# A two-layer graph transformer on one core: tile 0's layer between counted tiles, and norm, token mixing and projections as one stage

### What does this kernel compute?

```
edge_index = stack([src, dst]);  deg = max(segment_sum(1, dst), 1)
xn = layernorm(x)
# first layer, graph part
neigh = segment_sum(xn[src], dst) / deg
h = layernorm(xn @ W_self.T + neigh @ W_neigh.T + bias) * gamma + beta
# first layer, mixing part
V, T = xn @ W_v.T, xn @ W_theta.T
x = x + h + mean(V) + xn @ (T.T @ V) / (n sqrt(d))
# first layer, memory part: 8 heads, best 8 of 256 x 256 keys
x = x + sum_k relu(xn2 . w_down[i_k]) * softmax(scores)_k * w_up[i_k]      (xn2 = layernorm(x))
xn = layernorm(x)
# second layer: edge attention needs Q, K, V = xn @ W_qkv.T + b
# second layer: token mixing
q = softmax(q, features of a head);  k = softmax(k, tokens)
context = k v per head;  mixed = (context^T q) @ w_out.T + b_out
x = x + edge_attention + mixed
x = x + expert_ffn(layernorm(x))            (8 experts, 2 of them for each token)
```

### Which lines change?

Four things change.

In stage 1 the layer of tile 0 is worked out on the way. After the first count ScalarE copies the counts to cnt_f as well; PE turns them in three pieces between counts 1 to 3, adds up the neighbours after count 3, turns them after count 4, and makes the first layer after count 6; own, h_sum and cnt_f (by then tile 1's counts) are kept for stage 2. The two PSUM banks of psT alternate over sixteen numbered results (bank). A count no longer clears its PSUM with zeros: its first pass, written out ahead of the loop, starts with start=True; the loop's least number of passes becomes two. The sum over nodes becomes four products with one column instead of one with 512.

In stage 2 the neighbours' work of tile 0 is gone from the start; that of tile 1 moves behind the first scores; SyncE's first load of counts is tile 2's, and eye2 and rdeg stand behind DVE's next_rows.

Stages 3 to 5 become one, stage_tokens: the norm is made inside the loop of queries and values; then keys and projections alternate, with the turning of the exponents in between; then the last projections alternate with the turned contexts and mix; the mixed products come last. transposed_norm, stage_token_mix and stage_projections go, and two of the three barriers. ScalarE's logarithms start after the fifth projection (index 4). There is one buffer of full and of parts instead of two.

The diff, cut to its core:

```
 stage_prepare, DVE
-            dve.tensor_scalar(many_u[:, :], bounds_f[:, 3, :], 1.0, 1.0, ALU.max, ALU.add)
+            dve.tensor_scalar(many_u[:, :], bounds_f[:, 3, :], 3.0, 1.0, ALU.max, ALU.add)
+            for t in range(NT):
+                one_hots(t, t % 2)
+                if t == 2:
+                    first_degrees()
+                elif t == 6:
+                    add_mean()
 stage_prepare, ScalarE (after counts(0))
+            act.activation(cnt_f[:, :], C2[0][:, 0:NP], ACT.Copy).then_inc(s["cnt_f"], 1)
+            keep_product(0, 0)
+            keep_turned(1, own)
+            counts(1)
+            keep_piece(2, 0)
+            keep_piece(3, 1)
+            keep_product(4, 1)
...
 stage_prepare, PE
-                mm = pe.matmul(psT[:, 1, :], ones[:, :], x, start=t == 0, stop=t == NT - 1)
+                for m in range(KC):
+                    mm = pe.matmul(psT[:, 1, m:m + 1], x[:, m * P:(m + 1) * P], ones[:, 0:1], start=t == 0 and m == 0, ...)
...
-                for a, n in CHUNKS:
-                    pe.matmul(C2[b][:, a:a + n], zero[:, 0:P], zero[:, 0:n], start=True, stop=True, skip_group_check=True)
-                with pe.Fori(0, many) as i:
+                for j in range(4):
+                    pe.wait_ge(s[f"hot{b}"], before * 4 + (j + 1))
+                    for a, n in CHUNKS:
+                        mm = pe.matmul(C2[b][:, a:a + n], hot_dst[:, b, j, :], hot_src[:, b, j, a:a + n], start=j == 0, ...)
+                    mm.then_inc(s[f"hot_free{b}"], 1)
+                with pe.Fori(1, many) as i:
...
+            def bank(n):
+                if n < 2:
+                    pe.wait_ge(s["flipped"], 3)
+                elif n - 2 < MEAN:
+                    pe.wait_ge(s["kept"], n - 1)
+                elif n - 2 == MEAN:
+                    pe.wait_ge(s["added"], 1)
+                else:
+                    pe.wait_ge(s["kept"], n - 2)
+                return psT[:, n % 2, :]
...
             count(0)
+            product(0, 0)
+            turn(1, c.xn_rows(0))
+            count(1)
+            piece(2, 0)
+            piece(3, 1)
+            product(4, 1)
+            count(2)
+            piece(5, 2)
+            product(6, 2)
+            count(3)
+            neighbours(7)
+            count(4)
+            product(8, 3)
+            turn(9, near)
+            count(5)
+            mean(10)
+            product(11, 4)
+            count(6)
+            first_layer(12)
+            count(7)
+            product(13, 5)
+            count(8)
+            product(14, 6)
+            product(15, 7)
+            count(9)
 stage_layer0, PE
-            turn_own(pe, 0)
-            for g in range(3):
-                turn_counts(pe, 0, g)
-            neighbours(pe, 0, 0, NT)
-            turn_near(pe, 0)
             mixed(pe, 0)
-            from_near(pe, 0)
             for g in range(3):
                 turn_counts(pe, 1, g)
-            neighbours(pe, 1, 0, NT)
             turn_rows(pe, 0)
...
             scores(pe, 0)
             for b in range(2):
                 project(pe, 1, b)
+            neighbours(pe, 1, 0, NT)
             turn_own(pe, 1)
-            turn_near(pe, 1)
             scores(pe, 1)
             for b in range(2):
                 project(pe, 2, b)
+            turn_near(pe, 1)
             mixed(pe, 1)
             from_near(pe, 1)
 stage_tokens (new), PE
+            def turn(t):
+                pe.wait_ge(s["rows"], t + 1)
+                if t >= 2:
+                    pe.wait_ge(s["xout"], t - 1)
+                for k in range(KC):
+                    mm = pe.transpose(psX[:, t % 2, k * P:(k + 1) * P], rows[:, t % 2, k * P:(k + 1) * P], c.ident[:, :])
+                mm.then_inc(s["turned"], 1)
...
+            turn(0)
+            turn(1)
             for t in range(NT):
+                queries(t)
+                if t + 2 < NT:
+                    turn(t + 2)
+                values(t)
+            pe.wait_ge(s["xout"], NT)
+            for g in range(3):
+                keys(0, g)
+            for m in range(PAIRS):
+                for g in range(3):
+                    project(m, g, 1)
+                    turn_keys(m, g)
+                for g in range(3):
+                    if m + 1 < PAIRS:
+                        keys(m + 1, g)
+                    else:
+                        project(PAIRS, g, 0)
+                    if g == 0:
+                        contexts(m)
+            project(5, 0, 1)
+            turn_context(0)
...
+            mixing(2)
+            mixing(3)
+            for t in range(NT):
+                mixed(t)
 stage_tokens (new), DVE
+            for t in range(NT):
+                dve.wait_ge(s["q"], t + 1)
                 dve.tensor_reduce(qmax[:, :], heads(psW[:, t % 2, :]), AX, ALU.max)
...                                ALU.subtract).then_inc(s["qd"], 1)
+                if t + 2 < NT:
+                    turn_next(t + 2)
+                dve.wait_ge(s["qexp"], t + 1)
...
+                dve.wait_ge(s["v"], t + 1)
+                dve.tensor_tensor(v[:, t, :], psW[:, 2 + t % 2, :], bv[:, :], ALU.add).then_inc(s["vout"], 1)
...
+            for t in range(NT):
+                add_mixed(t)
+                if 5 + t < NT:
+                    unlinked(5 + t)
 stage_tokens (new), ScalarE and SyncE, last part
+            whole(7, 1)
+            keep_mix(2)
+            keep_mix(3)
+            for t in range(5, NT):
+                log(t)
...
+            for t in range(5, NT):
+                save_log(t)          (which then loads the counts of tile t + 2)
```

More of the change, by code:

```diff
@@ new lines, in product, with mean @@
+            def product(n, i):
+                to = bank(n)
+                left, right, m = (gram, wv, KC - 1 - i) if i < KC else (wth, m1, i - KC)
+                pe.wait_ge(s["w"], 48)
+                for k in range(KC):
+                    mm = pe.matmul(to, left[:, k, m * P:(m + 1) * P], right[:, k, :], start=k == 0, stop=k == KC - 1)
+                mm.then_inc(s["made"], 1)
+            def mean(n):
+                to = bank(n)
+                pe.wait_ge(s["xbar"], KC)
+                for k in range(KC):
+                    mm = pe.matmul(to, xbar[:, k, :], wv[:, k, :], start=k == 0, stop=k == KC - 1)
+                mm.then_inc(s["made"], 1)
@@ new lines, in piece, with turn @@
+            def piece(n, g):
+                to = bank(n)
+                pe.wait_ge(s["cnt_f"], 1)
+                for a in range(4 * g, min(4 * g + 4, NT)):
+                    mm = pe.transpose(to[:, a % 4 * P:(a % 4 + 1) * P], cnt_f[:, a * P:(a + 1) * P], c.ident[:, :])
+                mm.then_inc(s["made"], 1)
+            def turn(n, rows):
+                to = bank(n)
+                for k in range(KC):
+                    mm = pe.transpose(to[:, k * P:(k + 1) * P], rows[:, k * P:(k + 1) * P], c.ident[:, :])
+                mm.then_inc(s["made"], 1)
@@ new lines, in neighbours, with first_layer @@
+            def neighbours(n):
+                to = bank(n)
+                for a in range(NT):
+                    mm = pe.matmul(to, sent[:, a, :], c.xn_rows(a), start=a == 0, stop=a == NT - 1)
+                mm.then_inc(s["made"], 1)
+            def first_layer(n):
+                to = bank(n)
+                pe.wait_ge(s["ahead"], 96)
+                pe.wait_ge(s["kept"], 10)
+                for k in range(KC):
+                    pe.matmul(to, own[:, k, :], ws[:, k, :], start=k == 0, stop=False)
+                for k in range(KC):
+                    mm = pe.matmul(to, nearT[:, k, :], wn[:, k, :], start=False, stop=k == KC - 1)
@@ L414, in _ @@
-            mm.then_inc(s["mean"], 1)
-            for t in range(KC + 1, NT - 1):
-                count(t)
-                product(t - 1)
-            count(NT - 1)
+            product(0, 0)
[11 more added lines that the diff above has]
+            product(8, 3)
@@ new lines, in mixed @@
+            def mixed(t):
+                if t == 0:
+                    pe.wait_ge(s["mout"], KC)
+                    pe.wait_ge(s["full"], 7)
+                elif t >= 3:
+                    pe.wait_ge(s["yout"], t - 2)
+                for k in range(KC):
+                    mm = pe.matmul(psW[:, t % 3, :], c.xnT[:, k, t * P:(t + 1) * P], mix[:, k, :], start=k == 0, stop=k == KC - 1)
+                mm.then_inc(s["y"], 1)
+            turn(0)
+            turn(1)
+            for t in range(NT):
+                queries(t)
+                if t + 2 < NT:
+                    turn(t + 2)
+                values(t)
@@ L1242, in _, with turn_next, lowest, split @@
         def _(dve):
+            def turn_next(t):
+                if t >= 2:
+                    dve.wait_ge(s["turned"], t - 1)
+                norm.normalise(dve, t, rows[:, t % 2, :]).then_inc(s["rows"], 1)
+            def lowest(m):
+                dve.wait_ge(s["k"], m + 1)
+                dve.tensor_reduce(low[:, m:m + 1], WIDE[0][:, 0:N], AX, ALU.max)
```

(31 more changed lines are left out.)

709 lines of the change are left out of this document (348 added, 361 removed).

### What does the profiler show before the change?

How to read it: one execution, slowest core, us unless ns; L and a number is a source line. 1 busy time by engine, 2 the same in 40 slices (tenths; PEclk the granted TensorE clock), 3 DMA queues, 4 the chain that set the end, 5 groups by cost and what they waited for, 6 DMA issues and landing times. The chain is left out here.

```text
span 2236.0 us, 31082 instructions
## 1 busy us (share of the span) xinstructions
PE 1948.7 (87%) x10042; PEld 1082.3 (48%) x10043; DVE 1317.6 (59%) x3824; ACT 738.9 (33%) x1743; POOL 773.0 (35%) x849
## 2 busy tenths in 40 slices
PE   7998888988988988978769897699999884999997
PEld 4343433433433433433134453377777544777675
DVE  5883398898988988988753053176666423111111
ACT  0011244444444444443221130056666320222221
POOL 0000277777777777777700000011111000212211
PEclk9998998989999999999979898899999985999999
DMA  4001299999999999999930083355532142343451
GB/s 157 12 24 73 89 401 400 386 407 400 391 404 391 401 405 397 393 399 398 403 134 0 17 247 106 111 177 147 148 113 89 53 175 89 109 113 109 124 175 28
DMA packets 142939, 480.28 MB, mean 215 GB/s; under 512 B 16607, under 2 KB 17279, under 8 KB 142561
## 3 DMA queue, kind: packets, MB, share of 16 engines
q0 software_dynamic: 99952, 353.16, 41.9%
q1 hardware_dynamic: 42864, 125.60, 16.9%
HBM read 446.58 MB, written 32.11 MB: 214 GB/s over the span
## 5 line engine op out<-in xcount | busy, mean ns | idle before, releaser
L489 POOL DMA_INDIRECT m_ring<-in_table,m_rows_at x640 | 651.9, 1019 | 258.6 <-issue 144.1
L854 PE MATMUL m_acc<-m_ring,m_diag 64*64 64x512 f32 x2560 | 424.4, 675 | 129.5 <-ACT m_diag L663 129.5
L549 DVE CUSTOM_DVE_ANT_0 m_ring<-m_ring,m_coming,m_part 128x512 f32<-128x512 f32 x640 | 442.3, 747 | 43.0 <-DMA m_ring<-in_table,m_rows_at 33.5
L854 PEld LDWEIGHTS m_acc<-m_ring,m_diag 64*64 64x64 f32 x2560 | 136.1, 145 | 382.6 <-ACT m_diag L663 288.5
L663 ACT ACTIVATE m_diag<-m_eye,m_inner 128x64 f32<-128x64 f32 x640 | 222.3, 348 | 278.8 <-DVE m_inner L549 278.7
L1921 PEld LDWEIGHTS e_psU<-e_rowsT,x_w 128*128 128x128 f32 x1472 | 170.5, 194 | 14.2 <-issue 14.2
L1404 DVE CUSTOM_DVE_ANT_0 a_prob<-a_psS,xnT 128x1250 f32<-128x1250 f32 x80 | 116.8, 1460 | 102.3 <-PE a_psS L1341 102.3
L1921 PE MATMUL e_psU<-e_rowsT,x_w 128*128 128x128 f32 x1472 | 171.0, 278 | 3.0 <-DMA x_w<-in_we 1.9
L1930 PE MATMUL e_psY<-x_w,e_hT 128*128 128x512 f32 x368 | 161.7, 592 | 0.0
L1341 PE MATMUL a_psS<-a_k,a_q 128*128 128x512 f32 (+1 forms) x480 | 116.6, 379 | 20.7 <-DMA a_k<-qk_parts 16.3
L1327 POOL DMA_DIRECT2D a_q<-qk_parts x80 | 43.0, 539 | 257.5 <-PE a_psS L1341 257.1
(11 more groups left out here) (327 smaller groups left out, 2649.8 us busy)
## 6 DMA issues: line engine op xcount, KB each, us to landing
x_w<-in_we SPq DMA_DIRECT2D x16, 2048.0 KB, 11.0
xnT<-edge_log_counts SPq DMA_DIRECT2D x40, 640.0 KB, 3.9
m_ring<-in_table,m_rows_at POOLq DMA_INDIRECT x640, 6.7
qk_parts<-p_parts SPq DMA_DIRECT2D x32, 320.0 KB, 4.0
a_k<-qk_parts SPq DMA_DIRECT2D x32, 320.0 KB, 9.6
edge_log_counts<-p_log_cnt SPq DMA_DIRECT2D x10, 640.0 KB, 6.2
a_q<-qk_parts POOLq DMA_DIRECT2D x80, 64.0 KB, 2.1
edge_counts<-cnt SPq DMA_DIRECT2D x10, 320.0 KB, 2.1
```

The source lines that it names most:

```text
L489: pool.indirect_dma_start(ring[:, slot, :], None, ins["table"], bass.IndirectOffsetOnAxis(rows_at[:, h, k:k + 1], 0)).then_inc(s_land[slot ...
L549: dve.tensor_tensor_reduce(ring[:, slot, 0:D], ring[:, slot, 0:D], coming[:, t % 2, :], part[:, b, k:k + 1], 0.0, ALU.mult, ALU.add, inner ...
L854: mm = pe.matmul(acc[to, i, :], diag[rows, h % 2 * TOPK + k, :], ring[rows, nth % RING, D:2 * D], start=h == 0 and k < 2, stop=h == HEADS ...
```

### How fast was the old version?

| | |
|---|---|
| median of three runs | 2231.5 us |
| the profiled execution | 2237.73 us, span 2236.0 us |
| mean granted TensorE clock | 0.936 |
| PE (matmul) busy | 1948.7 us, 87% |
| DVE busy | 1317.6 us, 59% |
| POOL busy | 773.0 us, 35% |
| ScalarE busy | 738.9 us, 33% |
| DMA | 480.28 MB, mean 215 GB/s |
| instructions | 31082 |

### What happened to the run time?

Change in run time: -2.2%.

The changed kernel takes 2183.4 us (median of four runs, 2182.5 to 2184.0) against 2232.6 before: a ratio of 0.978, 95% interval 0.977 to 0.980, so 49 us less. Forecast were 2188 and -43. Timed again beside the experiments it took 2177.8 against 2231.2, ratio 0.976 (0.9745 to 0.9775). The profiled execution is one of 2182.5, span 2180.8.

The account below looks back on a forecast made before the run. Stages between barriers, each with its own bound: PE holds up counting, DMA the 862 us of gathers. 10 - 37 - 16 = -43 on the profiled 2237.7 gives 2194.7; the runs' median lies 6.2 lower, so 2188, range 2172 to 2204.

Parts of the forecast that it names:

- Counting stage, +10: Stage 1: tile 0's layer put between counts lies on PE's path; 10 us longer, bounds +5 to +16.
- The column sums, taken at 0: Counting stage: eight one-column instructions a tile replace two of 512 columns; -2 to +5 in ten tiles, 0 taken.
- Layer stage, -37: Stage 2: first gather 23.5 after the stage's start instead of 61.3, less 0.8 lost; bounds -40 to -28.
- rival C: Layer stage: tile 1's work ends 10 us later than said, DMA idles, gathers take 872 instead of 862; 2198, chance 0.2.
- the 0.8: Layer stage: loss allowed for POOL waiting on ring slot 0, freed by the first accumulation; bounds 0 and 6.
- Third stage, -16: Norm, mixing and projections as one stage: 287 us instead of 303.4; bounds -30 to -3.
- the pause: Queries of tiles 0 to 7: PE waits 2.4 each for DVE's normalised rows, making a pass 9.7.
- half clock after ten of sixteen gaps: Queries and values: the layer stage's rate of half-clock stretches applied to eight waits, 1.7 each; 8.5, bounds 0 and 14.
- the logs' cycle: Last phase of the third stage: logs of tiles 5 to 9 follow at 7.5 through SP; the last addition holds PE 2.7.
- Rival A: Third stage's queries and values: PE stays at 1.2 GHz throughout; +62, 2250, chance 0.03.
- B: Third stage's queries and values: DVE's chain is hidden and the clock holds; -27, 2161, chance 0.07.
- D: Counting stage: DVE's one-hots are the pace and PE's work hides, +2 instead of +10; 2180, chance 0.1.

Follow-up runs that it names:

- tokens-only half: The kernel before with its old stages 1 and 2, and only the new stage of norm, mixing and projections: 2208.1 us, ratio 0.990.
- start-flag run: The kernel before with only the clearing of a count changed (start flag instead of zero products, at least two passes): 2226.2 us, ratio 0.998.
- tile 1's work ahead: The changed kernel with tile 1's ten neighbour products put back before PE turns tile 0's rows: 2185.3 us, ratio 0.980 to the kernel before.

### Why was the prediction right?

**Counting stage, +10: +9.5.** PE is the pace. The column sums, taken at 0, are 0.82 a tile (18.68 to the next product at 19.50) after 0.86. The removed zeros are worth 0.54 a count, 5.4 in ten (5.4), and 5.2 by the stage's lengths. The Trainium skill says (TensorE: Matmul & The Clock Gate, LDWEIGHTS) that the time of a weight load goes by its columns. The trace agrees: eight loads of 128 columns with one column streamed behind each take 0.82, 0.10 each.

**Layer stage, -37: -38.2.** First gather 23.9 after the start (23.5). The terms: first product 6.5 (6), 3.9 from DVE's add to the end of coming (217.53 to 221.46; 3.9), the projections at low clock +1.3 (+1.2). Little lay between ring and first accumulation, 18.6 against 21, and it held: rival C did not come, the 0.8 was not lost. That the little sufficed is in part luck, since C stood only some 2 us away.

**Third stage, -16: -23 in the mean, -26 in the profile that the sum was made against.** The mechanism was the one named, eight waits for normalised rows. The terms that were mis-sized, in the profiled execution (277.6 instead of 287):
- the pause, put at 2.4 with the pipeline's end in it, is 2.2 by that count (2.01 in the row and 0.17 of the products' end), and a pass 9.53 instead of 9.7: 1.4 less in eight. DVE's three instructions take what was said (starts 0.77 and 0.61 apart, and 0.54 for the last: 1.92 of 1.93); the allowance for gaps was too large.
- half clock after ten of sixteen gaps of the layer stage was carried over to these eight: 8.5. It came after three, 1.7 each: 5.1, so 3.4 less. In the tokens-only half it came after two.
- the logs' cycle, put at 7.5 from a save to the log two tiles on, takes 4.3 here, and with it the 2.7 that the last log addition was to hold PE are gone:

```profile
1345.09 0.33 SPq L1090 DMA_DIRECT2D edge_log_counts<-t_log_cnt  x1
1345.46 0.43 SPq L1086 DMA_DIRECT2D t_cnt<-edge_counts  x1
...
1349.38 1.36 ACT L1323 ACTIVATE t_log_cnt<-t_cnt,t_tiny 128x1280 f32<-128x1280 uint16 x1 [8.61 <-DMA t_cnt<-edge_counts]
```

The 7.5 was read the earlier trace rows where SyncE had issued four DMAs of qk_parts just ahead (1349.07, 3.39 long); in the new stage nothing else is under way then, and the saves land in 3.5 us in the median instead of 6.2. That the company is the cause is argued, not tried. These three terms are 7.5 of the 9.4; what remains is spread over the stage in pieces of 0.6 and less.

Rival A (half clock all through) and B (no waits) fell by the trace: 0.90 granted in the phase, eight waits. D fell by the start-flag run. The counting stage, the first gather, the length of the gathers and the stage's length came where the last part of the prediction put them; the waits, 2.0, lie below its 2.2 to 2.5.

A part of the forecast's error is of another kind, and it hid some of the rest. The sum was made against one execution, in which the three old stages were 303.4 long; in two others they were 294.9 and 299.4, 299.3 in the mean. Against the means the forecast had the old part 4.1 too long and the new one 10.7 too long (287 against 276.3), and only the difference of 7 is seen in the table. That two errors of one sign stood on both sides of the subtraction is luck. With them the total came out 6 from the measured 49 less.

### What carries over to other kernels?

When two chains alternate on one engine and a third piece of work stands between them, write down for each engine what is ahead of the piece: here moving one call by a few lines, on either engine, was worth 23 us of this stage, as much as the rewrite of the whole stage. Work moved out of a stage's start is paid back at its full price only if it was on the way to the resource that bounds the stage; here 38 us came from starting the same 848 us of gathers earlier. Even there some of the price is lost again: ten products of 8.85 put back ahead of the first gather made it only 5.3 later. A row names the last link of a wait, not its root: when it names another engine's instruction, read that instruction's own row too. Here PE waited for a copy, and the copy for a load.

### What did the hardware show that was not expected?

- Eight pauses of 2.0 in passes of 9.5 us gave half clock (1.2 GHz) after two or three of them, with undisturbed passes between, and 1.7 us lost each time (3.4 us at half clock): after pauses 2, 4 and 6 in the first profile of the changed kernel, 3, 5 and 7 in the second, 4 and 6 in the tokens-only half, 4, 6 and 8 with tile 1's work ahead. Pauses of 1.15 or 0.29 in passes as long gave none, in one profile each.
- The ten products of a neighbour sum ahead of the first projection gave it full clock: 2.02 for its sixteen instructions in all four profiles with them there, 3.14 to 3.75 in all seven of the layer stage that has them behind. Some of what is taken off a path this way comes back as a slower instruction behind it.
- The same three old stages differ by up to 8.5 us between executions (294.9, 299.4, 303.4, at granted clocks of 0.94, 0.92 and 0.91). Over a whole execution the granted clock was 0.936 in the profile of the kernel before and 0.944 and 0.955 in the two of the changed kernel, which is half clock for some 286, 244 and 196 us.
- The 4 KB of bq landed 8.1 after they were issued right behind the 2048 KB of Wq, and 3.2 after they were issued right behind 512 KB of it.
